# Maxima of the later attention as rows of their own, routing ranks on GpSimd, ternary weights compared on VectorE

### What is the reference?

```python
def xattn0(q, c):                     # 32 query heads of 8, 8 key heads, keys = values = c
    qh, kh = heads(q, 32), heads(c, 8)
    return softmax(qh @ kh.T / sqrt(8)) @ kh            # grouped: 4 query heads a key head

def ffn0(xf):                         # 8 routed experts, 2 chosen, and a shared one
    scores = sigmoid(xf @ gate_w.T)
    sel = top_k(scores + expert_bias, 2)                # ties: the lower index first
    for each chosen e:  rin = xf * scores[e]
        out += (silu(rin @ w1[e].T) * (rin @ w3[e].T)) @ w2[e].T
    return out + (silu(xf @ sw1.T) * (xf @ sw3.T)) @ sw2.T

def xattn1(q, c):                     # 16 heads of 16, causal
    qp, (k, v) = q @ Wq.T, split(c @ Wkv_expand.T)
    s = where(causal, qp @ k.T / sqrt(16), lowest)      # per head
    return (softmax(s) @ v) @ Wout.T

def bitlinear(x, w):
    scale = 127 / clip(max|x| by row, 1e-5);   xq = round(x * scale) / scale
    ws = clip(mean|w| by row, 1e-5);           wq = clip(round(w / ws), -1, 1)
    return (xq @ wq.T) * ws

x = x + xattn0(layernorm(x), ctx)
x = x + ffn0(layernorm(x))
x = x + xattn1(layernorm(x), ctx)
x = x + bitlinear(gelu(bitlinear(x_ln := layernorm(x), w1)), w2)
```

### Which lines change?

In stage C the two bf16 columns of each head's maximum leave the query stack. GpSimd writes them into a matrix of their own of 128 columns, of which the last 32 hold 16 heads of high and 16 of low parts; one transpose a half (C5) turns them into 32 rows, which are copied for each head of the half to rows 96 to 127 of its query stack. The key stack has, in those 32 rows, ones at the head's own two rows and zeros elsewhere, so C6 multiplies over 128 rows instead of 98. The routing ranks of stage B are summed up on GpSimd (new part R) from the comparisons that VectorE leaves. The ternary weights were made by a GpSimd subtraction (SQ1, SQ2) and one VectorE instruction that compares with zero and multiplies with the sign; now VectorE compares with the scale, writes a bf16 0 or 1, and multiplies in a second instruction, and GpSimd's pass is gone. All four programs are in a new order, with new banks and fills; of them the diff below shows TensorE's and VectorE's. In ScalarE's program all four C5 evictions stand (two before), in GpSimd's R/0 comes ahead of SA1 and R/1 behind B0/1.

```diff
 NP = 6
 QREP = (3, 2, 1)
 K0, K1 = NP * HD0, NP * HD1
-KM0, KM1 = K0 + 2, K1 + 2
+KM0 = K0 + 2
 
 E, HID = 8, 128
 NE = E + 1
...
 
 PROGRAMS = {
     "tensor": """
-        K2/1@7 K1/0@4 A1.0/0@0 A1.1/0@6 A2.0/0@4 A1.0/1@7 A2.1/0@0 A1.1/1@6 A3.0/0@2 A2.2/0@4 A4.0/0@0 A2.0/1@6 A2.3/0@2
-        A3.1/0@4 A3.2/0@5 A4.1/0@2 A2.1/1@0 A3.3/0@4 A2.2/1@6 A4.2/0@2 A3.0/1@5 A4.3/0@0 A5.0/0@4 A2.3/1@6 A4.0/1@2
-        A5.1/0@0 A3.1/1@5 A6.0/0@1 A3.2/1@6 A4.1/1@2 A3.3/1@4 A6.1/0@5 A4.2/1@6 A4.3/1@0 K2/0@4 A5.0/1@3 A5.1/1@2 B1/0@0
-        A6.0/1@7 A6.1/1@5 B2/0@0 B3/0@2 B4/0@4 S1.0/0@0 B5.0/0@7 B5.1/0@2 B1/1@6 S1.1/0@3 B2/1@6 B3/1@0 B5.2/0@4
-        B6.0/0@3 B6.1/0 B4/1@6 B5.0/1@0 B5.1/1@2 K3.0/0@5 C1/0@4 B6.0/1@0 B5.2/1@2 C2/0@6 K3.1/0@7 B6.1/1 C3.0/0@2
-        S2/0@6 C3.1/0@7 K3.0/1@1 C4.0/0@4 C1/1@7 C4.1/0@2 C2/1@7 C5.0/0@0 K3.1/1@6 C5.1/0@5 C3.0/1@3 C6.0/0@0 C3.1/1@6
-        C4.0/1@2 C6.1/0@4 C4.1/1@6 C7.0/0@0 C7.1/0 C5.0/1@1 C8/0@0 C5.1/1@4 C6.0/1@2 C9/0@7 C6.1/1@0 C10/0@7 C7.0/1@5
-        C7.1/1 C8/1@2 C9/1@2 C10/1@5 D1/0@4 D2.0/0@6 D2.1/0@1 D1/1@4 D2.0/1@1 D2.1/1@2 D3.0/0@3 D3.1/0@7 D4/0@2 D3.0/1@6
-        D3.1/1@1 D4/1@5
+        K1/0@5 K2/0@6 A1.0/0@0 A1.1/0@5 K2/1@7 A2.0/0@0 A1.0/1@4 A2.1/0@2 A1.1/1@5 A2.2/0@0 A3.0/0@4 A3.1/0@6 A2.3/0@2
+        A4.0/0@4 A3.2/0@1 A2.0/1@6 A4.1/0@4 A2.1/1@0 A3.3/0@2 A4.2/0@6 A2.2/1@4 A5.0/0@3 A4.3/0@0 A3.0/1@6 A3.1/1@7
+        A2.3/1@2 A4.0/1@4 A4.1/1@6 A5.1/0@0 A3.2/1@3 A6.0/0@1 A3.3/1@4 A6.1/0@5 A4.2/1@2 A4.3/1@0 K3.0/1@4 K3.0/0@7
+        A5.0/1@3 A5.1/1@6 B1/0@2 K3.1/0@4 A6.0/1@5 B2/0@0 A6.1/1@6 B3/0@2 B5.0/0@5 B4/0@6 B5.1/0@5 S1.0/0@4 S1.1/0@0
+        B1/1@2 B6.0/0@3 B5.2/0@6 B2/1@5 B6.1/0 B3/1@6 B4/1@4 B5.0/1@2 C1/0@6 B5.1/1@1 C2/0@7 B6.0/1@0 B5.2/1@1 C3.0/0@6
+        C3.1/0@2 B6.1/1 C4.0/0@4 S2/0@6 K3.1/1@2 C4.1/0@0 C1/1@5 C5.0/0@7 C2/1@5 C6.0/0@6 C5.1/0@4 C3.0/1@3 C3.1/1@0
+        C6.1/0@4 C4.0/1@6 C4.1/1@2 C7.0/0@0 C7.1/0 C5.0/1@5 C8/0@1 C5.1/1@0 C6.0/1@2 C9/0@4 C6.1/1@0 C10/0@6 C7.0/1@2
+        C7.1/1 C8/1@7 C9/1@7 C10/1@0 D1/0@1 D2.0/0@3 D2.1/0@7 D1/1@2 D2.0/1@6 D2.1/1@4 D3.0/0@0 D3.1/0@7 D4/0@3 D3.0/1@0
+        D3.1/1@6 D4/1@7
         """,
...
     "vector": """
-        A0/0 Z/0 A0n/0 KS/0 A0/1 A1l/0 A0n/1 K2/1 K1/0 A1l/1 A2.0/0 A2.1/0 A3.0/0 A2.2/0 A2.3/0 A2.0/1 A2.1/1 A2.2/1
-        A3.0/1 A2.3/1 A3.1/1 A6.0/0 A3.3/1 A6.1/0 B0/0 B0n/0 B1/0 A6.0/1 A6.1/1 K2/0 B2/0 B0/1 B2s/0 B3/0 B0n/1 B1/1
-        B5.0/0 S1.0/0 S1.1/0 B4/0 B5.1/0 SF1.0/0 B2/1 SF1.1/0 B2s/1 SF1.2/0 B6/0 C0/0 B3/1 C0n/0 B5.0/1 B5.1/1 B4/1 C1/0
-        B5.2/1 C2/0 B6/1 C0/1 C0n/1 S2/0 C4.0/0 C4.1/0 C2/1 C5.1/0 C3.0/1 C3.1/1 SF2.0/0 C4.0/1 C4.1/1 C5.0/1 C8/0
-        SF1.3/0 C9/0 SF2.1/0 C10/0 D0/0 SF2.2/0 C8/1 D0m/0 SF2.3/0 D0n/0 C10/1 D0/1 D0m/1 D2.0/0 D2.1/0 D0n/1 D2c.0/0
-        D2c.1/0 D2.0/1 D2d.0/0 D2.1/1 D2d.1/0 D2c.0/1 D2c.1/1 D2d.0/1 D2d.1/1 D4/0 D3.1/1 D4/1
+        A0/0 Z/0 A0n/0 KS/0 A0/1 A1l/0 A0n/1 A1.0/0 A1l/1 A2.0/0 A2.1/0 K2/0 A2.2/0 K2/1 A2.3/0 A2.0/1 A2.1/1 A2.2/1
+        A3.0/1 A3.1/1 A2.3/1 A5.1/0 A6.0/0 A6.1/0 B0/0 B0n/0 A5.0/1 K3.0/0 A5.1/1 B2/0 A6.0/1 B2s/0 A6.1/1 B5.0/0 B0/1
+        B3/0 B0n/1 B4/0 S1.0/0 B1/1 SF1.0/0 B2/1 B2s/1 B6/0 C0/0 S1.1/0 SF1.1/0 SF1.2/0 C0n/0 B3/1 C1/0 B5.0/1 B4/1 C2/0
+        C3.1/0 B6/1 C0/1 C4.0/0 C0n/1 S2/0 C4.1/0 SF2.0/0 C2/1 SF2.1/0 C3.0/1 SF2.2/0 C4.0/1 C4.1/1 C8/0 C9/0 SF1.3/0
+        C10/0 D0/0 SF2.3/0 C8/1 D0m/0 D0n/0 C10/1 D0/1 D0m/1 D2.0/0 D2.1/0 D0n/1 D2c.0/0 D2c.1/0 D2.0/1 D2d.0/0 D2.1/1
+        D2d.1/0 D2c.0/1 D2c.1/1 D2d.0/1 D2d.1/1 D4/0 D3.1/1 D4/1
         """,
 }
 
 
 FILL = """
-    K2/1:16 A1.0/0:1 A2.0/0:3 C8/1:2 C10/1:1 D2.0/0:2 D1/1:8 D2.0/1:2 D3.0/0:3
+    K1/0:16 A1.0/1:2 A3.1/0:1 A3.2/0:2 C3.0/1:3 C8/0:2 C8/1:2 C10/1:1 D2.0/0:2 D1/1:9 D2.0/1:2 D3.0/0:3
     """
...
         xTB = each("xTB", [P, DC, P])
         eB = each("gate_exp", [P, E])
         rt = {n: each(f"route_{n}", [P, E]) for n in ("den", "score", "v", "rank", "sel", "half", "c")}
-        gt = each("gt", [P, E, E])
-        eq = each("eq", [P, E, E])
+        above = each("above", [P, E, 2 * E])
         tB = each("tB", [P, NE * HID])
         hB = tB
         hTB = [t[:, 0:NE, :] for t in PA]
...
         VC = each("VC", [P, H1, SLOT])
         krestC = each("key_restC", [P, D])
         qrestC = each("query_restC", [P, D])
-        KSC = each("key_stackC", [P, H1, KM1], BF16)
-        QSC = each("query_stackC", [P, H1, KM1], BF16)
-        KC = each("KC", [KM1, H1, P], BF16)
-        QC = [q[0:KM1].rearrange("p h w -> p (h w)").rearrange("p (h t) -> p h t", t=P) for q in QS]
+        KSC = each("key_stackC", [P, H1, P], BF16)
+        QSC = each("query_stackC", [P, H1, K1], BF16)
+        NM = each("max_parts", [P, 2, P], BF16)
+        KC = each("KC", [P, H1, P], BF16)
+        QC = [q[:].rearrange("p h w -> p (h w)").rearrange("p (h t) -> p h t", t=P) for q in QS]
         xTC = xTB
         nmC = each("neg_maxC", [P, H1])
         PC = [t[:, 0:H1, :] for t in PA]
...
         def repeated(v, n, d):
             h = v.shape[-1] // d
             return v.rearrange("p (h d) -> p h d", d=d).unsqueeze(2).broadcast_to([P, h, n, d])
+
+        def maxima(ps):
+            return ps[:].bitcast(BF16)[K1:, 0:P].unsqueeze(1).broadcast_to([P - K1, H1 // 2, P])
 
         def heads(v, d):
             return v.rearrange("p (h d) -> p h d", d=d).unsqueeze(2)
...
             def turn_heads(s, src, h0):
                 ps, full = s.fill()
                 for i in range(H1 // 2):
-                    last = transpose(bf(ps)[0:KM1, i * P:(i + 1) * P], src[:, h0 + i, :], identb[:])
+                    last = transpose(bf(ps)[0:src.shape[2], i * P:(i + 1) * P], src[:, h0 + i, :], identb[:])
                 last.then_inc(full, 1)
 
             def K3(s, u, j):
+                pe.wait_ge(once["KSC_set"], 1)
                 s.wait("KSC")
                 turn_heads(s, KSC[u], j * H1 // 2)
...
                 scores(ps, mask, K1, QC[u], KC[u], j).then_inc(full, 1)
 
             def C5(s, u, j):
+                ps, full = s.fill()
                 s.wait("nmC", j + 1)
-                turn_heads(s, QSC[u], j * H1 // 2)
+                transpose(bf(ps)[:, 0:P], NM[u][:, j, :], identb[:]).then_inc(full, 1)
 
             def C6(s, u, j):
                 ps, full = s.fill()
                 s.wait(f"QmC{j}")
-                scores(ps, maskT, KM1, KC[u], QC[u], j).then_inc(full, 1)
+                scores(ps, maskT, P, KC[u], QC[u], j).then_inc(full, 1)
 
 
             def C7(s, u, j):
...
 
             def K3(s, u, j):
                 ps = s.read()
-                copied(s, KC[u][:, 8 * j:8 * j + 8, :].rearrange("p h t -> p (h t)"), ps[:].bitcast(BF16)[0:KM1], f"KC{j}")
+                copied(s, KC[u][:, 8 * j:8 * j + 8, :].rearrange("p h t -> p (h t)"), ps[:].bitcast(BF16), f"KC{j}")
 
 
             def A1h(s, u):
...
 
             def C3(s, u, j):
                 ps = s.read()
-                copied(s, QC[u][:, 8 * j:8 * j + 8, :].rearrange("p h t -> p (h t)"), ps[:].bitcast(BF16)[0:KM1], f"QC{j}")
+                copied(s, QC[u][0:K1, 8 * j:8 * j + 8, :].rearrange("p h t -> p (h t)"), ps[:].bitcast(BF16)[0:K1], f"QC{j}")
 
             def C5(s, u, j):
                 ps = s.read()
-                copied(s, QC[u][:, 8 * j:8 * j + 8, :].rearrange("p h t -> p (h t)"), ps[:].bitcast(BF16)[0:KM1], f"QmC{j}")
+                copied(s, QC[u][K1:, 8 * j:8 * j + 8, :], maxima(ps), f"QmC{j}")
 
             def C6(s, u, j):
                 exps(s, j, PC[u], float(HD1) ** -0.5, "PC")
...
             def Z0(s, u):
                 chain(g.memset(VA[:, :, :, HD0:SLOT], 0.0))
                 g.memset(VA[:, :, :, ONE0:ONE0 + 1], 1.0).then_inc(S["VA"][0], 1)
+
+            def Z3(s, u):
+                for k in KSC:
+                    chain(g.memset(k[:, :, K1:], 0.0))
+                    for i in range(2):
+                        chain(g.memset(k[:].rearrange("p h w -> p (h w)")[:, K1 + H1 * i:(H1 - 1) * (P + 1) + K1 + H1 * i + 1:P + 1], 1.0))
+                chain(g.memset(NM[0][:].rearrange("p j w -> p (j w)"), 0.0))
+                g.memset(NM[1][:].rearrange("p j w -> p (j w)"), 0.0).then_inc(once["KSC_set"], 1)
 
             def Z1(s, u):
                 for v in VC:
...
             def K3(s, u):
 
                 s.wait("kvC_read")
-                pool.wait_ge(once["KSC_set"], 1)
                 chain(g.tensor_copy(KSC[u][:, :, 0:K1].rearrange("p h (s d) -> p h s d", s=2)[:, :, :, HD1:2 * HD1],
                                     repeated(krestC[u][:], 2, HD1)))
                 g.tensor_tensor(stack(KSC[u], 2, 1, HD1), heads(krestC[u][:], HD1), stack(KSC[u], 1, 1, HD1), ALU.subtract)\
...
 
             def C4(s, u, j):
                 s.wait("maxC", j + 1)
-                hi, lo = (QSC[u][:, 8 * j:8 * (j + 1), K1 + i] for i in range(2))
+                hi, lo = (NM[u][:, j, K1 + H1 * i + 8 * j:K1 + H1 * i + 8 * (j + 1)] for i in range(2))
                 two_parts(s, nmC[u][:, 8 * j:8 * (j + 1)], hi, lo, "nmC")
...
```

(99 more changed lines are left out.)

### What does the profiler show before the change?

One profiled execution on the slowest core, in us unless ns is written; L12 is line 12 of the kernel. 1 busy time (PEld: TensorE's weight loads), 2 busy tenths in 40 slices (PEclk: granted clock), 3 DMA queues, 4 the chain that ended last, 5 costly groups with the idle time before them and its releaser, 6 DMA issues.

```text
span 99.1 us, 1912 instructions; the slowest of 8 cores (98.0 to 99.1 us)
## 1 busy us (share of the span) xinstructions
PE 86.9 (88%) x670; PEld 52.5 (53%) x670; DVE 79.5 (80%) x194; ACT 56.7 (57%) x92; POOL 37.9 (38%) x86
## 2 busy tenths in 40 slices
PE   1999686999999999999999999989998959987750
PEld 0335354536247445648648887777866524333530
DVE  3794799988746894999999765986979978999961
ACT  5032977998979937855104089596438417427320
POOL 6312014361160199593059902610179352600000
PEclk9999999999999999999999999999999999999999
DMA  2858989998888000000000000000000000000011
GB/s 62 120 127 168 261 179 277 300 274 241 218 197 265 30 0 3 0 0 0 3 0 0 0 7 0 0 7 0 0 0 0 7 3 0 0 0 0 0 53 53
DMA packets 7945, 7.08 MB, mean 71 GB/s; under 512 B 960, under 2 KB 7872, under 8 KB 7936
## 3 DMA queue, kind: packets, MB, share of 16 engines
q1 hardware_dynamic: 7936, 6.96, 27.5%
HBM read 6.70 MB, written 0.26 MB: 70 GB/s over the span
## 4 chain that ended last, share of the span: by engine, by line
PE 66%; DVE 22%; issue 5%; ACT 4%; POOL 1%; POOLq 0%; DVEq 0%
PE pair L514 16%; PE pair L544 8%; PE pair L301 6%; DVE neg_maxA L1100 6%; PE pair L495 4%; PE pair L439 3%; PE pair L570 3%; PE pair L566 3%; DVE qscale L1212 3%; PE pair L618 2%; PE pair L600 2%; PE pair L533 2%; PE pair L502 2%; PE pair L434 2%; PE pair L484 2%
## 5 line engine op out<-in xcount | busy, mean ns | idle before, releaser
L301 PE MATMUL pair<-onesb 128*128 128x512 bf16 x38 | 12.2, 461 | 2.9 <-POOL identb L811 2.1
L710 ACT ACTIVATE PA<-pair 128x1024 f32<-128x1024 f32 x12 | 12.0, 1024 | 2.7 <-PE pair L570 2.1
L1100 DVE TENSOR_REDUCE neg_maxA<-pair 128x8 f32<-128x1024 f32 x8 | 9.3, 1218 | 0.4 <-PE pair L465 0.4
L733 ACT ACTIVATE tB<-pair,route_half 128x128 f32<-128x128 f32 x16 | 4.6, 368 | 8.3 <-PE pair L514 7.4
L301 PEld LDWEIGHTS pair<-onesb 128*128 128x128 bf16 x38 | 4.1, 115 | 8.3 <-issue 5.6
L544 PE MATMUL pair<-w2T,PA 128*128 128x256 f32 x36 | 8.3, 381 | 0.0
L514 PE MATMUL pair<-w1T,xTB 128*128 128x512 f32 x16 | 7.6, 599 | 0.0
L514 PE MATMUL pair<-w3T,xTB 128*128 128x512 f32 x16 | 7.5, 592 | 0.0
L544 PEld LDWEIGHTS pair<-w2T,PA 128*128 128x128 f32 x36 | 6.6, 190 | 0.8
L673 ACT ACTIVATE QA<-pair 128x1024 bf16<-128x1024 bf16 (+1 forms) x8 | 6.3, 813 | 1.0 <-PE pair L452 0.5
L903 POOL TENSOR_TENSOR f<-f,f_scales 128x512 f32<-128x512 f32 x4 | 5.4, 1379 | 1.2 <-DVE f_scales L1075 1.2
(11 more groups left out here) (198 smaller groups left out, 211.6 us busy)
## 6 DMA issues: line engine op xcount, KB each, us to landing
w1T<-in_w1T SPq DMA_DIRECT2D x1, 1024.0 KB, 10.1
w3T<-in_w3T SPq DMA_DIRECT2D x1, 1024.0 KB, 15.3
w2T<-in_w2T SPq DMA_DIRECT2D x1, 1024.0 KB, 14.3
f<-in_f1T SPq DMA_DIRECT2D x1, 1024.0 KB, 12.3
f<-in_f2T SPq DMA_DIRECT2D x1, 1024.0 KB, 9.0
x<-in_x SPq DMA_DIRECT2D x2, 128.0 KB, 2.7
WqT<-in_WqT SPq DMA_DIRECT2D x1, 256.0 KB, 10.1
WoutT<-in_WoutT SPq DMA_DIRECT2D x1, 256.0 KB, 7.0
```

The source lines that it names most:

```text
L301: nc.tensor.matmul(self.banks(part)[:, 0:BANK], onesb[:], onesb[:].unsqueeze(1).broadcast_to([P, BANK // P, P]), start=True, stop=True)
L710: op(dst[:, 8 * j:8 * (j + 1), :], ps[:].rearrange("p (h t) -> p h t", t=P), ACT.Exp, scale=scale).then_inc(S[name][s.tile], 1)
L733: ins = op(tB[u][:, (e0 + i) * HID:(e0 + i + 1) * HID], ps[:, i * HID:(i + 1) * HID], ACT.Tanh, scale=rt["half"][u][:, e0 + i:e0 + i + 1])
L1100: v.tensor_reduce(nm, ps[:].rearrange("p (h t) -> p h t", t=P), FREE, ALU.max, negate=True).then_inc(S["maxA"][u], 1)
```

### How fast was the old version?

| | |
|---|---|
| median of 3 runs | 101.25 us (101.09 to 101.26) |
| profiled execution | 100.89 us, span 99.1 us on its slowest core |
| busy in the span | TensorE 86.9, VectorE 79.5, ScalarE 56.7, GpSimd 37.9 us |
| chain that ended last | TensorE 66%, VectorE 22%, issue 5%, ScalarE 4% |
| transposes of C5 and C3 (L439) | 64, 221 ns each, pipelined |
| evictions of C3 and C5 | 1020 ns on ScalarE, 690 on VectorE (98x1024 bf16) |
| two-input VectorE operations | 128x128 f32 292 ns, 128x256 f32 about 422 ns |
| ternary pieces (L1087) | 4 of f1 989 ns, 4 of f2 863 ns |
| granted TensorE clock | 1.00 in every stretch |

### What did the forecast say?

TensorE was taken to bound the kernel where the change acts first, busy throughout 19 to 64.5 us. Gains of 1.0, 1.05 and 1.4 less 0.7 and 0.2 gave 2.6 us: 98.7 us, 8 in 10 between 96.6 and 100.6.

### Did it help?

New time over old: 1.0351, so slower.

The changed kernel takes 104.70 us (104.49 to 104.75, 5 runs) where the kernel before took 101.09 us beside it: a ratio of 1.0351, with a 95% interval of 1.0328 to 1.0374. It is 3.6 us slower, outside the range of 96.6 to 100.6 us and on the other side of the kernel before.

What follows compares the result with a forecast made beforehand.

Steps and rivals of the forecast that it cites:

- VectorE's added time is mostly off the path, charge 0.7 us: Eight two-instruction ternary pieces add 0.5 to 3.5 us on VectorE, which loses five routing steps a tile; 0.7 us charged.
- The strongest way to slower: late gate products, holes of over 3 us, 102.3 us: Longer ternary pieces and late routing coefficient push gate products behind TensorE's early transposes of them: 102.3 us; slower at all 0.09.
- Four single transposes for 32, 1.0 us on the path: On TensorE, four parts of eight 128x98 transposes become four single ones: about 1.6 us back, perhaps 1.0 on the path.
- The key and value product moved to the start, 1.05 us: Tile 0's keys' and values' product leaves TensorE's full stretch for the start, where it has slack: 1.05 us gained.
- The chain through VectorE from 72 to 79 us, 1.4 us: The first tile's normalised output is copied ahead of a 0.95 us ternary piece: about 1.4 of 1.95 us gained.
- Start and six more fills, 0.2 us lost: The start and six additional fills were expected to cost 0.2 us.

### Why was the prediction wrong?

The prediction said 98.7 us, from a gain of 2.6 us; measured were 104.70 us against 101.09. The main cause: GpSimd's sum of the second ternary matrix meets VectorE's new ternary product and the normalisation of stage C behind it, which read SBUF; they take 2.46 and 1.35 us instead of 0.43 and 0.41. TensorE, full in this stretch before, then waits 2.1 us for gate products, and on four of eight cores its clock falls behind the hole (to a mean of 0.80 over 8.6 us on the slowest). With the sum started about 1 us later and all else kept, the kernel took 102.52 us where the changed kernel took 105.25 on the same chip; on cores at full clock the length, a core's span counted from the end of its first 16 fills, fell from 93.1 to 90.7 us.

Step by step:

- *VectorE's added time is mostly off the path, charge 0.7 us.* This is the step that failed and made a loss of the gain. The durations were right (0.69 estimated and 0.685 measured for the comparison, 0.3 to 0.7 and 0.43 for the product), but they were taken alone. By its figures the eight pieces take 0.6 to 3.8 us more (it wrote 0.5 to 3.5); measured were 3.5, of which 2.0 are the held product. The cost is where the pieces lie: 93.0 - 90.7 = 2.3 us on a core, between the kernels with and without the meeting.
- *The strongest way to slower: late gate products, holes of over 3 us, 102.3 us.* The place was right, the gate products ahead of TensorE's transposes; the mechanism was not. Neither long pieces nor a late coefficient made them late: GpSimd had the coefficient at 48.30 us, after eight small steps and not seven, and the gate products that use it began at 54.30. And the price left out the clock, which gave 94.4 - 93.0 = 1.4 us on the slowest core; with nine matmuls of ones in the hole the wait fell to 0.18 us, no core's clock fell behind it, and the kernel took 103.80 us, on a chip where the kernel before took 102.94.
- *Four single transposes for 32, 1.0 us on the path.* The size came, but not by this way, so it is luck. With the sum late, from the second tile's query transposes to the first tile's output product TensorE needs 4.35 us where it needed 4.62, and 0.7 of the 4.35 are new fills: 0.95 us less without them. No transpose of maxima stood in that stretch, though. What left it is one of its four passes of scores (0.88 us): it now runs ahead of it, in the wait for the second tile's queries, where the first tile's transposes of maxima stood. Those of the second tile stood beside waits for other engines and not in the chain. This is read from the traces; no run changed it alone.
- *The key and value product moved to the start, 1.05 us.* It did not come back. With the sum late, the second tile's query part starts 58.83 us after the 16 fills, and 58.35 in the kernel before: 0.5 us later. There was slack at the start (ahead of the second tile's last expert product TensorE now idles 1.2 us, before 2.2), but these queries hang on that expert product, and TensorE's new program puts other parts ahead of it, the first tile's query transposes (0.89 us in the chain of the changed kernel) and half of the second tile's key transposes (0.45 us). A part that leaves a full stretch is worth its time only if nothing takes its place.
- *The chain through VectorE from 72 to 79 us, 1.4 us.* Between the two tiles' output products there are now 5.93 us, before 6.42: 0.5 us. The ternary piece no longer stands there, but the chain now runs over ScalarE, where the copies of the maxima (1.02 us each) wait behind another copy. That was read from the chain and not tried by itself.
- *Start and six more fills, 0.2 us lost.* There are seven more, 45 for 38. Three of the fills are issued after the wait that they were to bridge is over, since the part waits for its query stack first; taking them out gave 0.6 us of length (92.4 against 93.0).

Without the meeting the change is thus worth 0.5 - 0.3 - 0.5 = -0.3 us in length (90.7 against 91.0), and not -2.6, so the gains that were forecast were too large as well. With 2.3 us of holding, 1.4 us of clock and 0.4 us of a later start on the slowest core that makes the 3.8 us by which its span grew. That a start differs by up to 1.6 us between cores is not laid to the change.

The trace of the kernel before had the warning, and a mean hid it. Its ternary pieces of the first matrix have a mean of 989 ns, but VectorE's and GpSimd's timelines show what the long ones are made of:

```profile
...
74.22 1.72 DVE L1087 SCALAR_TENSOR_TENSOR f1q<-f,f1q 128x512 bf16<-128x512 f32 x1
...
76.19 1.42 DVE L1087 SCALAR_TENSOR_TENSOR f2q<-f,f2q 128x512 bf16<-128x512 f32 x1
...
78.57 0.67 DVE L1087 SCALAR_TENSOR_TENSOR f2q<-f,f2q 128x512 bf16<-128x512 f32 x1
...
```

```profile
...
72.89 4.17 POOL L908 TENSOR_TENSOR f<-f,f_scales 128x512 f32<-128x512 f32 x3
...
```

The pieces at 74.22 (first matrix) and 76.19 (second) took 1.72 and 1.42 us while GpSimd worked on its passes (72.89 to 77.06), the one after them 0.67. By this the same holding was there, though no run of that kernel took it away. It made the 0.95 us of the piece and the 0.69 us of "issue" behind it in the chain, and the prediction read them as the piece's own cost. The Trainium skill, page "SBUF — State Buffer", section "Who interferes with whom", states the rule for this: which of the two waits is a matter of which issues first. The trace agrees here too: each of the two pieces begins beside a pass and ends 0.55 us after it, less than the 0.67 us of a piece alone, and the pass issued before the first of them had ended took 1.72 us instead of 1.27.

### What carries over to other kernels?

When work moves between VectorE and GpSimd, lay the two timelines over each other, not the durations alone: here a GpSimd addition of 2.4 us was harmless beside VectorE work that read one input from the matmul banks (0.69 us) and held up a product of two tensors of SBUF (2.46 instead of 0.43). Where a group's mean is well above what its size asks for, look at its single instructions, as the excess may be a wait for another engine. A fill that is issued only when the wait is over delays the part behind it (three of them by 0.6 us here), and a hole in a full TensorE can cost its clock as well (1.4 us here).

### What was not expected of the hardware?

- The same wait of 2.11 to 2.12 us on all eight cores was followed by a lower clock on four of them (0.83 to 0.88 from 56 to 66 us) and by 1.00 on the other four; what sets them apart was not tried.
- The f32 product was held like the bf16 one (2.72 and 2.46 us), though a 512-wide f32 comparison of two tensors just ahead of it, issued before GpSimd's addition, was not (0.68 us).
- VectorE's normalisation, with one tensor of SBUF as input, was held too, 1.35 us against 0.41.
